# Edge records read a chunk at a time, selectors from squares, weights ahead of one-hots

## The edit

- Selectors: instead of two DVE passes over the positions (before the tile's end, and from its base on), ACT squares the distance of a position to the middle of the row's range, and one DVE pass compares the square with a quarter of the squared count. The positions become 16-bit integers, and the work is cut in pieces of up to 6 groups (`SUBS`).
- Records: PE multiplies each selector by the two bf16 parts of the records separately and adds them in PSUM. DVE reads the products of the four tiles of a chunk in one set of operations (tiles 1, 2 and 3 of chunk 0 one by one) after all selectors of the chunk, where before it read each tile's own after the next tile's selector. POOL is released for each such piece.
- The selector stores count on two semaphores, one for each buffer, so that a selector waits only for the earlier stores from its own buffer.
- Attention loop: still one tile a step (`BATCHES` of one tile each); the order in a step becomes edge weights, one-hots, scores, row values, where one-hots came first. The mask of empty slots in `row_values` is made ahead of the wait for the scores.

```diff
+SUB = 6
+BATCHES = [[t] for t in range(1, T)]
+NBATCH = len(BATCHES)
...
-PIECES = [(t, g, min(g + n, GROUPS[t])) for t in range(1, T) for n in [(14, 7)[CHUNK_K[t // 4] == 32]] for g in range(0, GROUPS[t], n)]
+PIECES = [(0, [1]), (0, [2]), (0, [3])] + [(c, list(range(4 * c, 4 * c + 4))) for c in range(1, NCH)]
+SUBS = [(t, g, min(g + SUB, GROUPS[t])) for t in range(1, T) for g in range(0, GROUPS[t], SUB)]
...
+    return len([x for x in SUBS if x[0] <= t])
...
-                sp.wait_ge(r_ok, t)
-                sp.dma_start(r_dram[:, FIRST[t] * P:FIRST[t + 1] * P], r_buf[t % 2][:, 0:GROUPS[t] * P]).then_inc(r_out, 16)
+                sp.wait_ge(r_ok, subs_upto(t))
+                sp.dma_start(r_dram[:, FIRST[t] * P:FIRST[t + 1] * P], r_buf[t % 2][:, 0:GROUPS[t] * P]).then_inc(r_out[t % 2], 16)
...
+            for n, (c, tiles) in enumerate(PIECES):
+                pool.wait_ge(idx_ok, n + 1)
+                for q in range(FIRST[tiles[0]], FIRST[tiles[-1] + 1]):
...
+            pack_out(0)
+            for c in range(NCH):
+                if c + 1 < NCH:
+                    pack_out(c + 1)
+                act.wait_ge(mid_ok, c + 1)
+                for n, (t, first, end) in enumerate(SUBS):
+                    if t in chunk_tiles(c):
+                        if n >= 2:
+                            act.wait_ge(r_ok, n - 1)
+                        i = t - chunk_tiles(c)[0]
+                        nc.scalar.activation(square[n % 2][:, 0:(end - first) * P], iota_e[:, first * P:end * P], ACT.Square,
+                                             bias=minus_mid[:, i:i + 1]).then_inc(square_ok, 1)
...
             def records(c):
                 K = CHUNK_K[c]
-                W = 2 * K + 3
                 pe.wait_ge(rec_ok, c + 1)
-                for n, (t, first, end) in enumerate(PIECES):
-                    if t in chunk_tiles(c):
-                        pe.wait_ge(r_ok, t)
+                for n, (of, tiles) in enumerate(PIECES):
+                    if of == c:
                         if n >= 2:
                             pe.wait_ge(rec_read, n - 1)
-                        for g in range(first, end):
-                            o = (g - first) * W
-                            mm = nc.tensor.matmul(bank[5 + n % 2][:, o:o + W], r_buf[t % 2][:, g * P:(g + 1) * P], rec(c)[:, t - chunk_tiles(c)[0], :],
-                                                  start=(g == first), stop=True, skip_group_check=True)
-                        mm.then_inc(rec_mm, 1)
+                        for t in tiles:
+                            whole, rest = rec(c)[:, t - chunk_tiles(c)[0], 0:K + 2], rec(c)[:, t - chunk_tiles(c)[0], K + 2:2 * K + 3]
+                            pe.wait_ge(r_ok, subs_upto(t))
+                            for g in range(GROUPS[t]):
+                                o = (FIRST[t] + g - FIRST[tiles[0]]) * (K + 2)
+                                r = r_buf[t % 2][:, g * P:(g + 1) * P]
+                                nc.tensor.matmul(bank[5 + n % 2][:, o:o + K + 2], r, whole, start=(o == 0), stop=True, skip_group_check=True)
+                                mm = nc.tensor.matmul(bank[5 + n % 2][:, o:o + K + 1], r, rest, start=False, stop=True, skip_group_check=True)
+                            mm.then_inc(rows_mm, 1)
...
-                link(nc.vector.tensor_tensor(ends[:, 0:nt], of[:, :, K], counts[:, t0:t0 + nt], ALU.add))
+                have = counts[:, t0:t0 + nt]
+                dve.wait_ge(square_ok, subs_upto(t0 - 1))
+                nc.vector.scalar_tensor_tensor(out=half_sq[:, 0:nt], in0=have, scalar=0.25, in1=have, op0=ALU.mult, op1=ALU.mult)
+                link(nc.vector.tensor_scalar(minus_mid[:, 0:nt], have, -0.5, 0.5, ALU.mult, ALU.add))
+                link(nc.vector.tensor_tensor(minus_mid[:, 0:nt], minus_mid[:, 0:nt], of[:, :, K], ALU.subtract))
+                dve.sem_inc(mid_ok, 1)
+                link(nc.vector.tensor_tensor(ends[:, 0:nt], of[:, :, K], have, ALU.add))
                 link(nc.vector.tensor_tensor(is_slot[:, 0:nt], ends[:, 0:nt], cap_of[:, t0:t0 + nt], ALU.subtract))
                 nc.vector.tensor_reduce(bad[:, 4 * c + 3:4 * c + 4], is_slot[:, 0:nt], AX.X, ALU.max)
-                nc.vector.tensor_copy(r[:, :, 2 * K + 2], row_up.broadcast_to([P, nt]))
+                nc.vector.tensor_copy(r[:, :, K + 1], row_up.broadcast_to([P, nt]))
                 link(nc.vector.tensor_copy(r[:, :, 0:K + 1], of[:, :, 0:K + 1]))
-                nc.vector.tensor_tensor(r[:, :, K + 1:2 * K + 2], of[:, :, 0:K + 1], r[:, :, 0:K + 1], ALU.subtract).then_inc(rec_ok, 1)
-            def selector(c, t):
-                K, i = CHUNK_K[c], t - chunk_tiles(c)[0]
-                n = GROUPS[t] * P
-                dve.wait_ge(r_ok, t - 1)
-                link(nc.vector.tensor_scalar(inside[:, 0:n], iota_e[:, 0:n], ends[:, i:i + 1], None, ALU.is_lt))
-                if t > 2:
-                    dve.wait_ge(rec_mm, len([1 for p in PIECES if p[0] <= t - 2]))
-                    dve.wait_ge(r_out, 16 * (t - 1))
-                nc.vector.scalar_tensor_tensor(out=r_buf[t % 2][:, 0:n], in0=iota_e[:, 0:n], scalar=lists_of(c)[:, i, K:K + 1],
-                                               in1=inside[:, 0:n], op0=ALU.is_ge, op1=ALU.mult).then_inc(r_ok, 1)
-            def edges(c, t):
+                nc.vector.tensor_tensor(r[:, :, K + 2:2 * K + 3], of[:, :, 0:K + 1], r[:, :, 0:K + 1], ALU.subtract).then_inc(rec_ok, 1)
+            def selectors(c):
+                for n, (t, first, end) in enumerate(SUBS):
+                    if t in chunk_tiles(c):
+                        i = t - chunk_tiles(c)[0]
+                        if first == 0 and t > 2:
+                            dve.wait_ge(rows_mm, t - 2)
+                            dve.wait_ge(r_out[t % 2], 16 * ((t - 1) // 2))
+                        dve.wait_ge(square_ok, n + 1)
+                        nc.vector.tensor_scalar(r_buf[t % 2][:, first * P:end * P], square[n % 2][:, 0:(end - first) * P], half_sq[:, i:i + 1], None,
+                                                ALU.is_lt).then_inc(r_ok, 1)
+            def edges(c):
                 K = CHUNK_K[c]
-                W = 2 * K + 3
-                for n, (of, first, end) in enumerate(PIECES):
-                    if of == t:
-                        m = end - first
-                        q = slice(FIRST[t] + first, FIRST[t] + end)
-                        dve.wait_ge(rec_mm, n + 1)
-                        src = bank[5 + n % 2][:, 0:m * W].rearrange("p (g w) -> p g w", w=W)
-                        sums = both[:, 0:m * (K + 1)].rearrange("p (g k) -> p g k", g=m)
+                for n, (of, tiles) in enumerate(PIECES):
+                    if of == c:
+                        q = slice(FIRST[tiles[0]], FIRST[tiles[-1] + 1])
+                        m = q.stop - q.start
+                        dve.wait_ge(rows_mm, tiles[-1])
+                        src = bank[5 + n % 2][:, 0:m * (K + 2)].rearrange("p (g w) -> p g w", w=K + 2)
                         hit = is_slot[:, 0:m * K].rearrange("p (g k) -> p g k", g=m)
-                        nc.vector.tensor_scalar(row_of[:, q], src[:, :, 2 * K + 2], -1.0, None, ALU.add)
-                        link(nc.vector.tensor_copy(sums, src[:, :, 0:K + 1]))
-                        link(nc.vector.tensor_tensor(sums, sums, src[:, :, K + 1:2 * K + 2], ALU.add))
+                        nc.vector.tensor_scalar(row_of[:, q], src[:, :, K + 1], -1.0, None, ALU.add)
+                        link(nc.vector.tensor_tensor(slot_of[:, q], pos_of[:, q], src[:, :, K], ALU.subtract))
+                        link(nc.vector.tensor_tensor(hit, iota_k[:, 0:K].unsqueeze(1).broadcast_to([P, m, K]), slot_of[:, q].unsqueeze(2).broadcast_to([P, m, K]), ALU.is_equal))
+                        link(nc.vector.tensor_tensor(hit, hit, src[:, :, 0:K], ALU.mult))
                         dve.sem_inc(rec_read, 1)
-                        link(nc.vector.tensor_tensor(slot_of[:, q], pos_of[:, first:end], sums[:, :, K], ALU.subtract))
-                        link(nc.vector.tensor_tensor(hit, iota_k[:, 0:K].unsqueeze(1).broadcast_to([P, m, K]), slot_of[:, q].unsqueeze(2).broadcast_to([P, m, K]), ALU.is_equal))
-                        link(nc.vector.tensor_tensor(hit, hit, sums[:, :, 0:K], ALU.mult))
+                        nc.vector.scalar_tensor_tensor(out=address[:, 0:m], in0=row_of[:, q], scalar=float(N), in1=tile_base[:, q], op0=ALU.mult, op1=ALU.add)
                         link(nc.vector.tensor_reduce(key_of[:, 0:m], hit, AX.X, ALU.add))
                         nc.vector.tensor_scalar(source[:, q], key_of[:, 0:m], -1.0, 0.0, ALU.add, ALU.max)
-                        link(nc.vector.scalar_tensor_tensor(out=address[:, 0:m], in0=row_of[:, q], scalar=float(N), in1=key_of[:, 0:m], op0=ALU.mult, op1=ALU.add))
-                        link(nc.vector.tensor_scalar(adj_at[:, q], address[:, 0:m], float(t * P * N - 1), 0.0, ALU.add, ALU.max))
```

(187 more changed lines are left out.)

120 lines of the change are left out of this document (30 added, 90 removed).

## What the kernel has to compute

```python
x = _layernorm(x + L0(x, x2, adj, ...))
# inside the second layer, h = x, adjacency without its diagonal
hW = h @ W
hp = (node_adj > 0).astype(hW.dtype) @ hW
hm = (node_adj < 0).astype(hW.dtype) @ hW
e_plus = leaky_relu(concat([hp, hm], axis=1) @ a, 0.2)[:, 0]
att = where(edge_adj > 0, e_plus[None, :], NEG_INF)
...
att = softmax(att, axis=1)
head = att * edge_adj @ hW          # three heads, averaged
edge_output = gru(node_adj @ h, h, ...)
node_output = gru(edge_support, h, ...)
x = _layernorm(x + de[:, None] * edge_output + dn[:, None] * node_output)
```

## Where the time went without the edit

| what | value |
|---|---|
| time, median of 3 (lowest to highest) | 1300.72 us (1294.5 to 1304.18) |
| profiled execution, its own time | 1297.66 us |
| profiled execution, span | 1295.7 us |
| busy PE / DVE / ACT / POOL | 886.2 / 901.5 / 620.9 / 317.8 us |
| mean granted TensorE clock | 0.818 |

### Its profile

The page is one execution under the profiler, slowest core; times in us unless marked ns, Lnnn a source line. Parts: engine busy times, 40 slices in busy tenths (PEclk is TensorE's granted clock), DMA queues, the critical chain, the costliest instruction groups (busy, mean ns, idle before and its releaser), DMA issues.

```text
span 1295.7 us, 16460 instructions
## 1 busy us (share of the span) xinstructions
PE 886.2 (68%) x3847; PEld 561.5 (43%) x3847; DVE 901.5 (70%) x3187; ACT 620.9 (48%) x1321; POOL 317.8 (25%) x386
## 2 busy tenths in 40 slices
PE   8999999999952121122219985097798786669884
PEld 6877777787740010000004673044444343324331
DVE  5776776776759887888870331867778777727878
ACT  7888888889850000000006310184677665533331
POOL 2000000000030465544351000977154534100000
PEclk9999999999985555555559977598699888879997
DMA  7777777777720000000002093434033322252542
GB/s 230 236 231 221 239 231 220 238 232 225 233 80 1 28 25 20 13 17 12 13 20 67 20 160 45 146 74 91 13 72 70 70 68 62 52 179 95 181 160 68
DMA packets 102805, 144.33 MB, mean 111 GB/s; under 512 B 17488, under 2 KB 75360, under 8 KB 102608
## 3 DMA queue, kind: packets, MB, share of 16 engines
q1 hardware_dynamic: 93424, 133.38, 34.4%
q0 software_dynamic: 9312, 10.21, 4.4%
HBM read 122.64 MB, written 20.91 MB: 111 GB/s over the span
## 4 chain that ended last, share of the span: by engine, by line
PE 41%; DVE 38%; DMA 8%; issue 6%; ACT 4%; SPq 1%; POOL 1%; DVEq 0%; ACTq 0%; POOLq 0%
PE bank L980 8%; PE bank L982 7%; PE bank L981 7%; DMA codes<-rden_dram 3%; PE bank L1054 3%; DVE low L1429 3%; DMA ring<-a_tiles 2%; DVE high L1737 2%; DVE low L1426 2%; PE bank L1135 2%; PE bank L1125 2%; DVE low L1513 2%; DVE weights L1642 2%; PE bank L1288 2%; DVE ring L1676 2%
## 5 line engine op out<-in xcount | busy, mean ns | idle before, releaser
L980 PE MATMUL bank<-a_parts,x_parts 128*128 128x512 f32 x512 | 203.9, 398 | 5.4 <-DVE a_parts L1400 5.0
L981 PE MATMUL bank<-a_parts,x_parts 128*128 128x512 f32 x512 | 200.3, 391 | 0.0
L982 PE MATMUL bank<-a_parts,x_parts 128*128 128x512 f32 x512 | 200.3, 391 | 0.0
L712 POOL DMA_INDIRECT codes<-h_dram,e_sc x139 | 162.8, 1171 | 145.2 <-PE bank L1135 98.5
L1400 DVE TENSOR_TENSOR a_parts<-ring,a_parts 128x512 fp32r<-128x512 f32 x256 | 165.5, 688 | 39.2 <-ACT a_parts L733 36.0
L680 POOL DMA_INDIRECT e_sc<-adj_flat,ring x139 | 135.2, 973 | 165.9 <-DVEq L1539 123.2
L733 ACT ACTIVATE a_parts<-ring 128x512 fp32r<-128x512 f32 x256 | 147.3, 623 | 36.1 <-DMA ring<-a_tiles 31.4
L1135 PE MATMUL bank<-high,codes 128*128 128x512 f32 x278 | 146.9, 680 | 0.3 <-ACT high L904 0.3
L904 ACT ACTIVATE high<-ring,v 128x128 f32<-128x128 f32 x417 | 128.0, 387 | 14.3 <-DVE v L1733 13.4
L735 ACT ACTIVATE codes<-ring 128x1024 f32 (+1 forms) x128 | 133.5, 1043 | 0.0
L761 ACT ACTIVATE ring<-bank 128x512 bf16<-128x512 f32 x32 | 19.0, 597 | 228.6 <-PE bank L999 228.6
(11 more groups left out here) (229 smaller groups left out, 1528.9 us busy)
## 6 DMA issues: line engine op xcount, KB each, us to landing
ring<-a_tiles SPq DMA_DIRECT2D x128, 512.0 KB, 4.3
low<-xx SPq DMA_DIRECT2D x128, 128.0 KB, 3.4
agg_dram<-codes SPq DMA_DIRECT2D x32, 256.0 KB, 2.4
codes<-agg_dram SPq DMA_DIRECT2D x8, 768.0 KB, 7.0
codes<-rden_dram SPq DMA_DIRECT2D x8, 768.0 KB, 8.7
codes<-r_dram SPq DMA_DIRECT2D x1, 4448.0 KB, 20.5
h_dram<-low SPq DMA_DIRECT2D x14, 256.0 KB, 7.9
e_sc<-adj_flat,ring POOLq DMA_INDIRECT x139, 2.4
```

Source lines behind the costliest of these rows:

```text
L712: pool.indirect_dma_start(he_all[:, HE_AT[t] + g, :], None, h_dram[0:T].rearrange("t p c -> (t p) c"), bass.IndirectOffsetOnAxis(ap=source ...
L980: nc.tensor.matmul(o, x_low_part, a_high_part, start=False, stop=True, skip_group_check=True)
L981: nc.tensor.matmul(o, x_high_part, a_low_part, start=False, stop=True, skip_group_check=True)
L982: mm = nc.tensor.matmul(o, x_high_part, a_high_part, start=False, stop=True, skip_group_check=True)
```

## Timing with the edit

Run time went down by 3.7%.

| | before | after |
|---|---|---|
| time, median (lowest to highest) | 1298.07 us (1294.5 to 1304.18) | 1249.8 us (1247.91 to 1252.62) |
| ratio, 95% interval | | 0.9625 (0.958 to 0.9671) |
| span of the profiled execution | 1295.7 us | 1246.0 us |
| busy PE / DVE / ACT | 886.2 / 901.5 / 620.9 us | 898.2 / 836.5 / 644.6 us |
| mean granted TensorE clock | 0.818 | 0.833 |

A forecast was written before the change was run, and what follows sets the result against it. The prediction took DVE to bound the edge stage, with PE, ACT and POOL waiting for it. Its terms summed as 1300.7 - 63 + 13 = 1251 us, between 1234 and 1272.

The forecast's parts named there:

- the two large terms: Edge stage, 63 us less from shorter DVE work; attention loop, about 13 us more from DVE waiting bare for PE's references.
- the waits for stores: Edge stage: most of DVE's 12 us of waits for stores goes; selector passes wait about 1.6 us a chunk.
- the place of ACT's square: Edge stage, each four-tile chunk: ACT's first square with its hand-overs takes 1.0 us, after the middles and before the selector passes.
- the mask: Attention loop: making the mask ahead of its wait gives nothing, since the scores are ready by then.
- The edge stage bound by DVE, 63 us to gain: Edge stage: DVE nearly always busy, others wait; seven chunks give 54 us, chunk 0 about 9, all reaching the end.
- A chunk of four tiles at 8.9 us instead of 16.6: Edge stage: placing, selectors and records of one four-tile chunk fall from 16.6 to 8.9 us, 7.7 less.
- The 0.9 us to the middles: Edge stage, each four-tile chunk: 0.9 us pass until the middles are made, before ACT's first square.
- Chunk 0: Edge stage: this chunk, with its larger tiles, gives about 9 us.
- The one-hots taken out of PE's shadow, 13 us to lose: Attention loop: with weights first, DVE waits bare for PE's references, 0.4 to 0.5 us a step, 31 steps, about 13 us.
- the 0.3 us that the prediction named for the references' way back: Attention loop: PE's references, done 0.45 us after DVE's hand-over, need nearly 0.3 us more to come back.
- The outcome that was named for a slower kernel: Attention loop: bare hand-overs cost over 2 us a step more, about 1315 us; slower by over 1% had chance 0.02.
- The rest of the kernel unmoved: Outside edge stage and attention loop: the forecast's sum, 1300.7 - 63 + 13 = 1251 us, has no term for other stages.

## Looking back

### Why the prediction was right

The forecast was 1251 us and the time 1249.8 us; the two large terms and their causes hold, while the waits for stores, the place of ACT's square and the mask were wrong.

**The edge stage bound by DVE, 63 us to gain: right.** The stage became 63.6 us shorter, and PE's first MLP matmul moved forward with it. The main cause of the measured outcome is that DVE does less in this stage, above all that it reads the records of four tiles in one set of operations: with tile-by-tile reads put back alone, the stage was 28 to 31 us longer and the kernel took 1274.86 us. The sum of the bf16 parts done in PSUM is worth 18.0 us of the stage (alone in the kernel before: 15.5 us of the kernel, ratio 0.9885), and the selectors from squares 9 to 11 us of the stage (with two passes put back alone the kernel took 1253.91 us, 4 to 6 us more). Together that is 56 to 60 us, measured in different kernels. The 4 to 8 us left were not isolated. They can be the order of selectors and reads, two fewer sets in chunk 0, and the separate counting of the stores of each buffer: where the kernel before waited 11.9 us for stores, the kernel after with two passes put back waited 6.5.

**A chunk of four tiles at 8.9 us instead of 16.6: right in sum, one part wrong in kind.** (The parts named add up to 8.8.) One traced chunk took 8.3 us; all seven took 8.3 to 10.9 and gave 56.7 us together where 54 were forecast. In the traced chunk the four selector passes (0.5 us each), the wait for the store of two tiles back (1.6 forecast, 1.59 measured) and the set of reads (2.6 forecast, 2.5 measured) came as sized, and the wait for PE was 0.48 us where 0.7 was forecast. The 0.9 us to the middles and 1.0 us for ACT's first square were sized right together, but not for the reason given: 1.85 us pass from the start of the placing to the first selector, and DVE fills them with its own placing, while the square is done 0.25 us earlier. All waits for squares in the stage are 1.5 us. Chunk 0 was forecast at 9 us less and gave 7.3.

**That most of the 12 us of store waits would go: wrong.** They rose to 16.3 us. Once the second pass is gone, DVE is back at the first of two buffers before its store has landed. The prediction said both, that these waits go and that 1.6 us a chunk comes in, and the sum held only because the second was in it. With the two passes back, the waits are 6.5 us: of the 25.3 us of the removed pass only about 10 reached the end of the stage.

**The one-hots taken out of PE's shadow, 13 us to lose: right in kind and nearly in size.** Between DVE's hand-over of the row values and PE's references nothing is left to do. DVE's wait there went from 2.1 to 16.5 us, 0.5 us in each of 31 steps. With the one-hots put first again the kernel took 1235.07 us, its loop 12.1 us less; with only this order put into the kernel before, the kernel was slower by 0.88% (0.54 to 1.23%), its loop by 10.4 us. The granted clock in the loop went from 0.86 to 0.84 with the order, and how much of the loss passes through it was not separated. Of the 0.3 us that the prediction named for the references' way back, the trace shows 0.04: in one traced step PE's products end at 949.07 us and DVE reads them at 949.11. The outcome that was named for a slower kernel, over 2 us a step, did not come: that wait is never over 1.1 us.

**That the mask ahead of its wait gives nothing: wrong by 1 to 3 us.** With the old order but the new row values, the loop took 246.1 us, less than the 249.2 of the kernel before; with the new order, 258.3 us against 259.6. DVE is busy 2.9 and 2.7 us less in it, so this is more than spread. The scores were there in time in 30 of 31 steps, so the earlier place gives nothing, but the mask's operation itself became cheaper: a tensor-with-scalars operation with a value for each partition and two steps, median 230 ns, is now a plain comparison of two tensors, median 169 ns; 31 times that is 1.9 us. The rest is not assigned.

**The rest of the kernel unmoved: right within some us.** Stages with no edit moved by +4.4, +4.9, -0.5 and -4.0 us. So part of the closeness of the total is luck: the two stages that the change touches gave 54.5 us where 50 were forecast, and the others took 4.8 back. Whether the 4.9 us of MLP and LayerNorm are spread or come from the change is open.

### What to carry to other kernels

On an engine that bounds a stage with small operations, count the operations before the elements: an operation on 256 elements took 0.42 us and one on 64 took 0.22, so joining four tiles' reads was worth about 30 us of the edge stage and the move of an addition into PSUM 18 us. A removed pass is worth only what remains after the next wait in line: here 25 us of DVE's time gave about 10 in the stage, because the store from a buffer used in turn then came last. Before reordering a loop, look at what an operation that seems out of place covers: the one-hots hid a round trip to PE, and taking them out cost 10 to 12 us that the change could have kept.

### What was not expected of the hardware

On 16 fp32 elements, a DVE comparison against a per-partition value with a second scalar step took 230 ns in the median, and a comparison of two tensors, one of them a broadcast column, 169 ns. On so few elements the plain two-tensor form was the faster one. The two differ in more than one thing, so which of them costs the 60 ns was not separated.

The selector stores, 96 or 128 KB each for most of the later tiles, kept DVE waiting for quite different times: 1.59 us in one chunk of the kernel after, up to 3.5 us elsewhere in the same stage. What makes the long ones long was not tried.
